# Decoder layer on one core: loads of the head on two queues, x and contexts ahead of the clearing, attention's transpose in another bank, row tiles planned from counts

### What is the reference?

```python
x = x + _L0_attn_ref(_layernorm(x, axis=-1), wq, wk, wv, wo, fq1_w, ..., norm_w)
x = x + _L0_xattn_ref(_layernorm(x, axis=-1), ctx_2048, ctx_2048, Wq, bq, Wk, bk, Wv, bv, Wo, bo)
x = x + _L0_ffn_ref(_layernorm(x, axis=-1), norm_w, gate_w, w13, w2, shared_gate_w, ...)

# attention 1: per head (dk = 16), one chunk of 64 tokens
q = (q @ fq1_w.T + fq1_b) * (q @ fq2_w.T + fq2_b)
k = (k @ fk1_w.T + fk1_b) * (k @ fk2_w.T + fk2_b)
s = jnp.where(mask, jnp.einsum('bhncd,bhnmd->bhncm', q * scale, k), 0.0)
o = einsum('bhncm,bhnmd->bhncd', s, v)
o = o * rsqrt(mean(o * o, -1) + EPS) * norm_w
...
# attention 2: softmax across the 16 heads of one token
score = jnp.einsum('bshd,bsgd->bshg', Q, K)
attn = jnp.einsum('bshg,bsgd->bshd', softmax(score), V)
...
# expert block, after an RMS norm
topk_w, topk_ids = jax.lax.top_k(softmax(x @ gate_w.T), 4)
buf = zeros((E, C, H)).at[sorted_eid, pos].set(x[tok], mode='drop')
g, u = split(einsum('ech,ehf->ecf', buf, w13), 2)
eo = einsum('eci,eih->ech', silu(g) * u, w2)
routed = zeros_like(x).at[tok].add(eo[sorted_eid, pos] * flat_w[order][:, None])
```

### What was edited?

Seven of the constant loads of the fold and five of the `w_in` loads go to the queue of ScalarE. GpSimd makes the constants that the fold needs first (`c_head`) and the zeros and the others afterwards (`c_setup`); VectorE clears part of `lent`. Part 2 of x now holds tiles 2 to 15 and is issued, with the contexts of tiles 0 to 3, before the setup is waited for; `c_t` has four buffers instead of two, and a context is loaded four tiles ahead. `lists` is dropped, and the lists lie in two buffers of `c_t`. The transpose of `att` goes to bank 3 of S instead of bank 1, with other waits. After the first pipeline, the blocks of the row tiles (`eid`) are made ahead of the lists, the first rows are loaded before the lists, the two sums that need the lists stand in step 2 of the row tiles, and ScalarE copies `dcol` two steps later.

```diff
@@ -116,7 +116,6 @@
 prod = lent[:, 4096:8192].rearrange("p (n c) -> p n c", n=4)
-lists = sb("lists", [P, 2, D])
 st_a = sb("st_a", [P, 6])
@@ -138,7 +137,7 @@
...
 x1T = sb("x1T", [P, KC, P])
-c_t = sb("c_t", [P, 2, KC, P])
+c_t = sb("c_t", [P, 4, KC, P])
 q_p = prod[:, 0, :].rearrange("p (b h i) -> p b h i", b=2, h=H)
@@ -222,8 +221,8 @@
...
 f_bd = early[:, 4 * P:8 * P].rearrange("p (n m) -> p n m", n=4)
-list_f = lists[:, 1, :].rearrange("p (c l) -> p c l", c=EC)
-list_i = lists[:, 0, :].rearrange("p (c l) -> p c l", c=EC).bitcast(I32)
+list_f = c_t[:, 3].rearrange("p k t -> p (k t)").rearrange("p (c l) -> p c l", c=EC)
+list_i = c_t[:, 2].rearrange("p k t -> p (k t)").rearrange("p (c l) -> p c l", c=EC).bitcast(I32)
 v_flat = v_t[:].rearrange("p c h t -> p (c h t)")
@@ -266,10 +265,10 @@
...
 s = {n: sem(n) for n in names}
-X_PARTS = [(0, 1), (1, 2), (2, 8), (8, 16), (16, 24), (24, 32)]
+X_PARTS = [(0, 1), (1, 2), (2, 16), (16, 32)]
 assert X_PARTS[-1][1] == NT
 x_in = [sem(f"x_in{n}") for n in range(len(X_PARTS))]
-c_in = [sem("c_in0"), sem("c_in1")]
+c_in = [sem(f"c_in{n}") for n in range(4)]
 FILLS = 16
@@ -372,34 +371,29 @@
...
     sp.dma_start(w_nat[:, 1, :, :], a["wk"].rearrange("(k p) d -> p k d", p=P)).then_inc(s["fold_in"], 16)
-    for n, name in enumerate(("fq1", "fq2", "fk1", "fk2")):
-        sp.dma_start(f_t[:, n, :], a[name]).then_inc(s["fold_in"], 16)
-    sp.dma_start(f_b[:], a["fb"]).then_inc(s["fold_in"], 16)
-    sp.dma_start(hn_w[:], a["hn_w"]).then_inc(s["fold_in"], 16)
-    sp.dma_start(w_o_raw[:], a["woT"].rearrange("(k p) d -> p k d", p=P)).then_inc(s["fold_in"], 16)
     def load_x(part):
...
         sp.dma_start(resid[:, a_:b_, :], x_d[a_ * P:b_ * P, :].rearrange("(t p) d -> p t d", p=P)).then_inc(x_in[part], 16)
-    for t in range(2):
-        load_x(t)
-        sp.dma_start(c_t[:, t, :, :], ctxT_d[:, :, bass.ds(t * P, P)]).then_inc(c_in[t], 16)
+    def load_c(t):
+        sp.dma_start(c_t[:, t % 4, :, :], ctxT_d[:, :, t * P:(t + 1) * P]).then_inc(c_in[t % 4], 16)
+    load_x(0)
+    load_x(1)
     sp.dma_start(w_v[:], a["wvT"].rearrange("(k p) d -> p k d", p=P)).then_inc(s["w_in"], 16)
...
     sp.dma_start(b_x[:], a["xb"].rearrange("(o n) d -> o n d", o=1).to_broadcast([P, 4, D])).then_inc(s["w_in"], 16)
-    sp.dma_start(nw[:], a["nw"].to_broadcast([P, D])).then_inc(s["w_in"], 16)
-    sp.dma_start(w_gate[:], a["gateT"].rearrange("(k p) e -> p k e", p=P)).then_inc(s["w_in"], 16)
-    sp.dma_start(w_sgu[:, :, 0, :], a["sg"].rearrange("(k p) f -> p k f", p=P)).then_inc(s["w_in"], 16)
-    sp.dma_start(w_sgu[:, :, 1, :], a["su"].rearrange("(k p) f -> p k f", p=P)).then_inc(s["w_in"], 16)
-    sp.dma_start(w_sd[:], a["sd"]).then_inc(s["w_in"], 16)
-    sp.wait_ge(s["setup_done"], 1)
+    load_x(2)
+    for t in range(4):
+        load_c(t)
+    sp.wait_ge(s["c_setup"], 1)
     sp.wait_ge(s["fold_done"], 4)
@@ -412,17 +406,13 @@
     def step(st):
-        if st.n < 2:
-            load_x(2 + st.n)
         if st.n == HEAD:
             sp.wait_ge(z_in, 16 * FILLS)
-            load_x(4)
-            load_x(5)
-        if not st.fixed or 2 <= st.n < NT:
-            st.wait("kv_ps", A2)
-            gate(sp, s["tick"])
-            sp.dma_start(c_t[:, st.q, :, :], ctxT_d[:, :, bass.ds(st.n * P, P)]).then_inc(c_in[st.q], 16)
+            load_x(3)
+        if 4 <= st.n < NT:
+            sp.wait_ge(s["kv_ps"], st.n - 3)
+            load_c(st.n)
         if st.fixed and HEAD - EXPERT_LOADS <= st.n < HEAD:
@@ -443,12 +433,6 @@
     pipeline(sp, step)
-    sp.wait_ge(sent[0], 16 * TOPK * (NT // 2))
-    sp.wait_ge(sent[1], 16 * TOPK * (NT // 2))
-    sp.dma_start(list_i[0:ER, :, :], list_d[0:E * CAP, :].rearrange("(c r p) o -> r c (p o)", c=EC, p=P)
-                 ).then_inc(s["lists_in"], 16)
     sp.wait_ge(s["eid_ok"], 1)
@@ -459,6 +443,10 @@
         load_rows(n, n)
+    for par in range(2):
+        sp.wait_ge(sent[par], 16 * TOPK * (NT // 2))
+    sp.dma_start(list_i[0:ER, :, :], list_d[0:E * CAP, :].rearrange("(c r p) o -> r c (p o)", c=EC, p=P)
+                 ).then_inc(s["lists_in"], 16)
     def feed(st):
@@ -509,6 +497,7 @@
...
     pe.wait_ge(s["setup_done"], 1)
+    pe.wait_ge(s["c_setup"], 1)
     pe.wait_ge(s["fold_done"], 4)
@@ -578,6 +567,7 @@
...
             st.wait("oT_ok", A2)
+            st.wait("attT_ok", T2 + 1)
             project(S[:, 3, 0:D], oT, w_o, "wo_ps")
@@ -608,8 +598,8 @@
...
             st.wait("v_ok", A1)
-            pe.wait_ge(c_in[st.par(A2)], st.dma(A2))
-            project(TA[:], c_t[:, st.par(A2)], W_kv.rearrange("p k n d -> p k (n d)"), "kv_ps")
+            pe.wait_ge(c_in[st.tile(A2) % 4], 16 * (st.tile(A2) // 4 + 1))
+            project(TA[:], c_t[:, st.tile(A2) % 4], W_kv.rearrange("p k n d -> p k (n d)"), "kv_ps")
         if st.on(T1):
@@ -639,9 +629,9 @@
...
             st.wait("att_ok", T2)
-            st.wait("attT_ok", T2 + 1)
+            st.wait("x1_ok", A2)
             st.wait("s_ok", A1)
-            flip(S[:, 1, D:2 * D], att, "attT_ps")
+            flip(S[:, 3, D:2 * D], att, "attT_ps")
         if st.on(C):
@@ -655,7 +645,6 @@
...
             st.wait("Q_cp", A2 + 1)
-            st.wait("attT_ok", T2)
             st.wait("x1T_ok", A2)
@@ -683,18 +672,21 @@
     pe.wait_ge(s["table_ok"], 2)
-    pe.wait_ge(s["table_ok"], 3)
-    for c in range(EC):
-        mm(S[:, 0, 0:MT], list_f[0:ER, c, :], hot[0:ER, c, :], start=(c == 0), stop=(c == EC - 1))
     for c in range(EC):
...
     for c in range(EC):
-        mm(S[:, 3, 0:E], ones[0:ER, :], past[0:ER, c, :], start=(c == 0), stop=(c == EC - 1))
-    for c in range(EC):
         last = mm(S[:, 2, 0:MT], ones[0:ER, :], hot[0:ER, c, :], start=(c == 0), stop=(c == EC - 1))
     last.then_inc(s["table_ps"], 1)
-    pe.wait_ge(s["plan_ok"], 1)
+    def list_sums():
+        pe.wait_ge(s["table_ok"], 3)
+        for c in range(EC):
+            mm(S[:, 0, 0:MT], list_f[0:ER, c, :], hot[0:ER, c, :], start=(c == 0), stop=(c == EC - 1))
+        for c in range(EC):
+            last = mm(S[:, 3, 0:E], ones[0:ER, :], past[0:ER, c, :], start=(c == 0), stop=(c == EC - 1))
+        last.then_inc(s["table_ps"], 1)
+    pe.wait_ge(s["eid_ok"], 1)
     pe.wait_ge(s["experts_in"], 16 * (EXPERT_LOADS + 4))
@@ -703,6 +695,9 @@
     def step2(st):
+        if st.n == 2:
+            list_sums()
+            pe.wait_ge(s["plan_ok"], 1)
         if st.on(0):
@@ -739,11 +734,22 @@
...
     act.preload_act_table_set("natural_log_exp_and_others")
+    for n, name in enumerate(("fq1", "fq2", "fk1", "fk2")):
+        act.dma_start(f_t[:, n, :], a[name]).then_inc(s["fold_in"], 16)
+    act.dma_start(f_b[:], a["fb"]).then_inc(s["fold_in"], 16)
+    act.dma_start(hn_w[:], a["hn_w"]).then_inc(s["fold_in"], 16)
+    act.dma_start(w_o_raw[:], a["woT"].rearrange("(k p) d -> p k d", p=P)).then_inc(s["fold_in"], 16)
+    act.dma_start(w_sgu[:, :, 0, :], a["sg"].rearrange("(k p) f -> p k f", p=P)).then_inc(s["w_in"], 16)
+    act.dma_start(w_sgu[:, :, 1, :], a["su"].rearrange("(k p) f -> p k f", p=P)).then_inc(s["w_in"], 16)
+    act.dma_start(w_sd[:], a["sd"]).then_inc(s["w_in"], 16)
+    act.dma_start(w_gate[:], a["gateT"].rearrange("(k p) e -> p k e", p=P)).then_inc(s["w_in"], 16)
+    act.dma_start(nw[:], a["nw"].to_broadcast([P, D])).then_inc(s["w_in"], 16)
     for n in range(4):
...
     act.wait_ge(s["setup_done"], 1)
+    act.wait_ge(s["c_setup"], 1)
     fill = expert_rows_d[0:E * CAP, :].rearrange("(f p c) d -> f p (c d)", f=FILLS, p=P)
@@ -838,7 +844,7 @@
...
             st.wait("attT_ps", T2)
-            copy(attT[:], tiles(S[:, 1, D:2 * D]), "attT_ok")
+            copy(attT[:], tiles(S[:, 3, D:2 * D]), "attT_ok")
         if st.on(C):
@@ -853,23 +859,22 @@
     pipeline(act, step)
-    act.wait_ge(s["plan_ok"], 1)
     def step2(st):
...
             copy(xgT[:, st.par(0)], tiles((TA, TB)[st.par(0)][:, 0:D]), "gx_ok")
-            if st.on(8):
-                act.wait_ge(eo_out[st.par(8, 4)], st.dma(8, 4))
-                gate(act, s["tick"])
-            nc.scalar.copy(dcol[:, st.par(0, 8):st.par(0, 8) + 1], rows_u[:, bass.ds(st.n, 1)])
         if st.on(1):
...
         if st.on(2):
+            if st.n == 2:
+                act.wait_ge(s["plan_ok"], 1)
+            if st.on(10):
+                act.wait_ge(eo_out[st.par(10, 4)], st.dma(10, 4))
+            nc.scalar.copy(dcol[:, st.par(2, 8):st.par(2, 8) + 1], rows_u[:, bass.ds(st.n - 2, 1)])
             st.wait("agT_ps", 2)
@@ -898,7 +903,9 @@
         v.wait_ge(s["linked"], links[0])
-    v.wait_ge(s["c_setup"], 1)
+    nc.vector.memset(lent[:, 4096:7168], 0.0).then_inc(s["linked"], 1)
+    link()
+    v.wait_ge(s["c_head"], 1)
     v.wait_ge(s["fold_in"], 16 * 9)
@@ -937,6 +944,7 @@
...
     v.wait_ge(s["setup_done"], 1)
+    v.wait_ge(s["c_setup"], 1)
     v.wait_ge(s["w_in"], 16 * 11)
@@ -1129,32 +1137,31 @@
...
     last.then_inc(s["table_ok"], 1)
-    v.wait_ge(s["lists_in"], 16)
```

(63 more changed lines are left out.)

### Where does the old version spend its time?

How to read it: one execution, slowest core, us unless ns; L and a number is a source line. 1 busy time by engine, 2 the same in 40 slices (tenths; PEclk the granted TensorE clock), 3 DMA queues, 4 the chain that set the end, 5 groups by cost and what they waited for, 6 DMA issues and landing times.

```text
span 1089.0 us, 38750 instructions
## 1 busy us (share of the span) xinstructions
PE 897.6 (82%) x14299; PEld 732.2 (67%) x14299; DVE 680.9 (63%) x2070; ACT 503.2 (46%) x1798; POOL 440.6 (40%) x485
## 2 busy tenths in 40 slices
PE   2656999899998999999999997638999999999100
PEld 2544678688787877878787875426888888888100
DVE  1124578778787887888888887623444444444598
ACT  1333446556465565656565552204555555555100
POOL 4000034435354353535444444542555555555200
PEclk9768899999999999999999998658999999999655
DMA  6999034451111111111111122313545454444697
GB/s 213 420 428 401 13 96 132 113 178 46 32 46 30 34 42 32 47 32 46 32 46 32 42 71 80 110 32 112 160 157 160 157 160 157 159 158 151 220 316 265
DMA packets 82675, 140.48 MB, mean 129 GB/s; under 512 B 14144, under 2 KB 67008, under 8 KB 80448
## 3 DMA queue, kind: packets, MB, share of 16 engines
q1 hardware_dynamic: 62272, 66.64, 20.6%
q0 software_dynamic: 17920, 37.84, 10.1%
q10 hardware_dynamic: 2304, 33.56, 7.3%
HBM read 62.29 MB, written 75.69 MB: 127 GB/s over the span
## 4 chain that ended last, share of the span: by engine, by line
PE 75%; DMA 9%; DVE 7%; POOL 3%; issue 3%; ACT 2%; another core or an unknown queue 1%; DVEq 0%; SPq 0%; POOLq 0%; ACTq 0%
PE TA L522 8%; PE S L522 8%; PE S L731 7%; PE QQ L716 6%; PE KK L716 6%; PE KK L551 5%; PE QQ L551 5%; PE QQ L542 4%; PE KK L531 4%; DMA c_t<-in_ctxT 4%; DMA resid<-in_x 4%; DVE w L1208 3%; PE S L604 3%; PE TB L586 3%; PE TB L517 2%
## 5 line engine op out<-in xcount | busy, mean ns | idle before, releaser
L1264 POOL DMA_INDIRECT expert_rows<-hrow,slot x128 | 124.1, 969 | 288.5 <-DVE slot L1104 239.5
L1307 POOL DMA_INDIRECT results<-v_s,dcol x160 | 153.6, 960 | 134.7 <-issue 84.3
L1271 POOL DMA_INDIRECT token_lists<-tid,slot x128 | 126.0, 984 | 39.0 <-issue 39.0
L731 PE MATMUL S<-w,v_t 128*128 x320 | 102.1, 401 | 0.1
L716 PE MATMUL QQ<-w,kblk 128*128 x320 | 83.3, 383 | 0.0
L716 PE MATMUL KK<-w,kblk 128*128 x320 | 82.8, 382 | 0.0
L1170 DVE COPY v_s<-S 128x256 f32<-128x256 f32 x160 | 68.0, 425 | 23.2 <-PE S L731 8.7
L522 PE MATMUL TA<-w,c_t 128*128 128x512 f32 x128 | 68.6, 661 | 10.5 <-DMA c_t<-in_ctxT 10.5
L531 PEld LDWEIGHTS KK<-w 32*32 32x32 f32 x4096 | 43.6, 110 | 37.7 <-issue 37.5
L1279 POOL TENSOR_TENSOR resid<-resid,y 128x256 f32<-128x256 f32 x32 | 23.9, 746 | 111.0 <-DVE y L962 110.3
L1163 DVE TENSOR_TENSOR ao<-QQ,ao 128x128 f32<-128x128 f32 x80 | 23.3, 292 | 70.3 <-ACT ao L871 69.4
(11 more groups left out here) (224 smaller groups left out, 2141.7 us busy)
## 6 DMA issues: line engine op xcount, KB each, us to landing
expert_rows<-resid ACTq DMA_DIRECT2D x16, 2048.0 KB, 29.6
soft<-expert_rows SPq DMA_DIRECT2D x160, 128.0 KB, 2.1
w<-results SPq DMA_DIRECT2D x32, 512.0 KB, 4.7
w<-in_w SPq DMA_DIRECT2D x5, 2048.0 KB, 11.4
c_t<-in_ctxT SPq DMA_DIRECT2D x32, 128.0 KB
out<-soft SPq DMA_DIRECT2D x32, 128.0 KB, 3.5
resid<-in_x SPq DMA_DIRECT2D x3, 1024.0 KB, 15.4
results<-v_s,dcol POOLq DMA_INDIRECT x160
```

Source lines behind the costliest of these rows:

```text
L731: mm(S[:, 2 + st.par(3), 0:D], agT[:, st.par(3), :], w2[:, bass.ds(e, 1), :].rearrange("p o d -> p (o d)"), start=True, stop=True).then_in ...
L1264: gp.indirect_dma_start(out=expert_rows_d, out_offset=bass.IndirectOffsetOnAxis(ap=slot[:, st.par(C), k:k + 1], axis=0), in_=hrow[:, st.pa ...
L1271: gp.indirect_dma_start(out=list_d, out_offset=bass.IndirectOffsetOnAxis(ap=slot[:, st.par(C), k:k + 1], axis=0), in_=tid[:, st.par(C), k: ...
L1307: gp.indirect_dma_start(out=results_d, out_offset=bass.IndirectOffsetOnAxis(ap=dcol[:, st.par(SCATTER, 8):st.par(SCATTER, 8) + 1], axis=0) ...
```

### What were the times without the change?

| what | value |
|---|---|
| time, median of 3 executions | 1,089.56 us (1,086.81 to 1,094.1) |
| the profiled execution's own time, and its span | 1,090.67 us, 1,089.0 us |
| mean granted clock of TensorE | 0.906 |
| busy: PE, VectorE, ScalarE, GpSimd | 897.6, 680.9, 503.2, 440.6 us |
| chain that ended last, by engine | PE 75%, DMA 9%, VectorE 7%, GpSimd 3%, issue 3%, ScalarE 2% |
| clearing: 16 DMAs of 2,048 KB on the queue of ScalarE | 29.6 us median from issue to landing |

### What was expected?

Bounds were PE's waits for x and a context behind the clearing, for ACT's attT copy, and for lists, plan and first rows. Head 41, full steps 8 and passage 11 sum to 60: 1,089.6 - 60 = about 1,030 us, range 1,010 to 1,052.

### Faster or slower?

New time over old: 0.9556, so faster.

| what | before | after |
|---|---|---|
| time, median of 4 executions | 1,091.83 us (1,086.81 to 1,095.54) | 1,044.24 us (1,036.71 to 1,045.63) |
| ratio to the kernel before | | 0.9556, 95% interval 0.9502 to 0.9611 |
| the profiled execution's own time, and its span | 1,090.67, 1,089.0 us | 1,036.71, 1,035.1 us |
| mean granted clock of TensorE | 0.906 | 0.926 |

The median of the kernel before is of four executions here, a fourth of 1,095.54 us beside the first three. The kernel is 47.6 us faster by the medians. The profiled execution after is the fastest of its four, so the two traces stand 53.9 us apart. On a second occasion the kernel after had a ratio of 0.9522 (0.9477 to 0.9567).

The account below looks back on a forecast made before the run.

Parts of the forecast that it names:

- the head: Up to about 111 us: x and contexts loaded ahead of the clearing let early steps run under it; 41 us.
- the full steps: The 27 or so full steps after the head: other bank removes PE's wait for ACT's attT copy; about 8 us.
- 2 to 2.5 steps: Head: steps 0 to 5 run under the clearing, winning steps of about 18.5 us, 37 to 46 us.
- The fold: In the head: folding, behind constants until 15.38, starts some 7 us sooner; expert loads in the clearing take about that back.
- The passage: To the expert tiles: blocks chosen from counts, loaded under the lists; step 2 near 735 instead of 747; 11 us.
- The bad case: Early steps at low clock (0.68 to 0.82), clearing delayed by expert loads, queues draining later: about 1,102 us; slower, chance 0.02.

### Why was the prediction right, and where its steps missed?

The forecast was 1,030 us, faster; 1,044.24 us were measured. The direction was right, and 48 us came of the 60 that it summed up (54 between the two traces). That the sum is so near is in part luck: between the traces the head gave 11 us less than forecast and the full steps 12 us more. The main cause of the outcome is that x and the contexts no longer stand behind the clearing: with those loads alone put back the kernel took 1,073.16 us, a ratio to the kernel before of 0.9785 instead of 0.9556 (25 us), and the projection of the context of tile 2 came at 108.08 instead of 80.11 us. The other large cause is one wait of PE in each step. With only that wait put back, the projection of Q again waiting for ScalarE's copy of attT, the kernel took 1,068.44 us, a ratio of 0.9722 (18 us). Each of the two differences is uncertain by about 8 us.

**The head: 41 us forecast, 30 measured.** The mechanism was right: the 33.56 MB of clearing keep the DMA engines full as before, to about 101 us now and 107 then, and the steps run under it. In the kernel before, the 128 KB of a context took 41.05 us, behind 1 MB of x on the same queue that took 77.9 us beside the clearing. In the kernel after, a context is issued at 47.80 us, in the middle of the clearing but with nothing ahead of it on its queue, and the last packet of that queue is done by 62.5 us, some 15 us later. So most of the 41 us came from the place behind x. The Trainium skill, "DMA: Bandwidth & Descriptors", section "Queues, rings and completion order", says that each DMA engine takes turns between the queue rows that have work, and works off the descriptors of one ring in order. By that rule a small load shares the engines with the clearing and queues behind what its own engine issued before it; the trace agrees, and the change helps because it issues the loads before the clearing has begun: 1.75 MB of x then took 14.4 us.

The step that failed is the count of "2 to 2.5 steps" won. It took for granted that steps 0 to 5 would be through when the clearing ends. It could have been priced by what PE stood still for these loads, 14.59 us for x and 10.54 us for the context. The two loads took 80.8 us, but steps ran beside the rest of that. After the change no load stopped the steps, but they weren't shorter than full ones. From the projection of tile 0 at 45.78 us they stood 17.2, 17.1 and 21.3 us apart, 18.5 on average. At 110.81 us the kernel was between the projections of tiles 3 and 4, about 1.5 steps ahead, 30.7 us at tile 2 and 29.6 at tile 4. The 21.3 us hold a pause of PE of 2.78 us (up to 88.80 us) for which the profile shows no cause. Part of the length was ScalarE, which issues the 16 clearing DMAs in the first steps at 0.9 us each (14.4 us in all): with GpSimd issuing them, tile 2 came another 6.2 us sooner, but tile 5 only 0.65 us, and the whole took 1,033.19 instead of 1,035.39 us.

**The fold: 7 us sooner forecast, 2.8 measured** (15.38 to 12.59 us). The step looked at the constants that released it before, and not at what would be last once they were gone. That was the load of woT, the seventh on ScalarE's queue: its first six take about 0.5 us each to issue, and it took 7.51 us from there. The forecast set against it 7 us that loads of expert weights would take back by coming into the clearing. That didn't happen: the clearing was issued 4 us sooner (from 18.1 instead of 22.1 us) and ended about 6 us sooner. Only one of these loads was issued beside it, at 82.5 us; the next came at 106.5 us, when it was over.

**The full steps: 8 us forecast, 19.6 measured.** The cause was read rightly, PE's waits for the copy of attT, but the step that sized it failed. It took 7.0 us from a window of 300 us late in the pipeline; even at that rate the 498 us of the 26 steps hold 11.6. From 120 to 650 us these waits add up to 20.8 us in 26 times, 12.4 of them before 350 us. There ScalarE itself stood still for up to 2.54 us at a time, four times and 8.7 us in all, ahead of that copy. The profile puts it down to no instruction or transfer of this core, and Q's wait handed the pauses on to PE. The kernel after still has four such pauses of ScalarE in these steps, of 1.72 to 2.13 us, but PE no longer waits for the copy. The step also left out that products take longer where PE keeps stopping: of the 19.6 us, 13.5 are idle time, and 6.0 are the same products taking less time (476.24 to 470.24 us). The kernel with the new bank and the wait put back had 23.6 us of this wait and steps of 19.73 us, against 18.80 for kernels without the wait beside it. The new waits on x1 and attT that came with the bank don't appear among PE's waits.

**The passage: 11 us forecast, 7 measured.** The plan ended 7.5 us after the last list entry had landed (680.40 to 687.87), 6.5 had been counted. More was off at the other end: the forecast put PE's third step over the row tiles before the change at 747 us, but the first product of row tile 1, which belongs to that step, already stood at 744.07. With the order of lists and rows alone put back this stretch was 21.4 us long, 5 us more than in the kernel after.

**The bad case** was early steps at a low clock and a clearing that drains later. The clock was 0.88 and 1.00 where the kernel before had 0.68 and 0.82: PE was busy for 45.7 of the 55 us from 54 to 109 us instead of 31.7. The clearing ended about 6 us sooner, not later.

### What carries over to other kernels?

Small loads that the next few steps need are issued before a bulk transfer begins and not beside it; ask of every step for which load of which queue stands in front of it. A copy between engines that a product doesn't use must not be in front of that product, since each pause of the copying engine then becomes one of TensorE. When such a wait is priced, add up its rows over the whole stage and not over a calm window of it, and when loads stop being the limit, count on the steps' own length as the next one.

### What did the runs show of the hardware?

- A load of 128 KB took 41.05 us beside the clearing with a megabyte of x issued ahead of it on its queue, and 41.14 us in another kernel with the same order. With nothing ahead of it on its queue, beside the same clearing, the packets of such a load were through about 15 us after its issue (47.80 to 62.5 us). 768 KB of x, issued first, took 39.7 us: what stands in front counts as much as the size.
- Engines stand still for 1.4 to 2.8 us at places where no instruction or transfer of this core releases them: ScalarE ahead of its square of o (`osq`), five times in the kernel before (1.41 to 2.54 us) and four times in the kernel after (1.72 to 2.13 us); PE inside a group of like products for 2.78 us in the kernel after and 2.51 us in its second trace. With GpSimd issuing the clearing, PE stood still for 2.23 us inside a group of 32. That pause was followed by a projection of 3.67 us instead of 1.98 at a lower granted clock. No run tried the cause.
- A wait on another engine costs TensorE more than its idle time. With the wait of Q for attT put back, the 26 steps took 24.1 us longer than in a kernel without it beside it: 15.3 us more idle time, and 8.8 us more for the same products (485.09 instead of 476.29 us), at a granted clock of 0.97 instead of 0.99.
- The same instructions gave steps of 18.42 us in two traces of the kernel after. On a chip other than that of the second trace they were 18.80 us in two kernels whose products and waits in these steps are the same, the one with the loads and the one with the plan put back. The kernel before took 0.8% longer there, and the steps 2%.
